# A second group norm whose sums come from accumulators instead of statistics instructions

## The diff under test

The two halves of a channel block's sum come from the accumulator of the residual addition. The sum of squares of (x1 + beta0) comes from one 128x1024 square on ScalarE with an accumulator; N x beta0, written once, completes the sum. The grouping matmul reads these 12 columns (`sum2`) with a matrix scaled once by SUBS / N, and the statistics and channel operations go. ScalarE's list gets the squares at four places in a stage.

```diff
-            stats_x1 ... bn_stats(st2[:, ct, h, :], x1[:, i, ct, h * HALF:(h + 1) * HALF])   (4 an image)
-            channel_x1 ... three operations on 128x8                                      (once an image)
+            def square_x1(c, i, ct):
+                act.wait_ge(*vec_x1(c, f"x1_{2 + ct}"))
...
+                nc.scalar.activation(junk2[:, :], x1[:, i, ct, :], ACT.Square, bias=beta0[:, ct:ct + 1],
+                                     accum_out=sum2[:, ct, 1, 0:1]).then_inc(act_gn2.sem, 1)
 # add_x, VectorE
-                                               ALU.mult, ALU.add).then_inc(vec_x1.sem, 1)
+                                               ALU.mult, ALU.add, accum_out=sum2[:, ot, 0, h:h + 1]
+                                               ).then_inc(vec_x1.sem, 1)
 # average_x1, TensorE
-                pe.wait_ge(*vec_gn2(c, "ex2"))
+                pe.wait_ge(*vec_x1(c, "x1_3"))
+                pe.wait_ge(*act_gn2(c, "sq1"))
...
-                nc.tensor.matmul(g2_ps, group, mv2[:, :, :, :].rearrange("p c s j -> p (c s j)"),
+                nc.tensor.matmul(g2_ps, group_n[:, :], sum2[:, :, :, :].rearrange("p c s j -> p (c s j)"),
 # ScalarE's list, one stage
                 if lp and cv:
                     finish(a - 2, 0, t - 2, 1)
                     finish(a - 2, 0, t - 2, 2)
+                if cv:
+                    square_x1(a, 0, 0)
...
                 if gn and not first:
                     norm_x(g, 0)
+                if cv:
+                    square_x1(a, 0, 1)
                 if lp:
                     pg_hi(p, 3)
...
                 if gn:
                     exps(g, 0, act_s0)
+                if cv and em:
+                    square_x1(b, 1, 0)
...
                 if cv:
                     pg_hi(a, 1)
+                    square_x1(b, 1, 1)
 # VectorE's list, one stage
-                if cv:
-                    dve.wait_ge(*vec_x1(a, "x1_2"))
-                    stats_x1(0, 0, 1)
                 if gn:
                     group_x(g)
                 if em:
                     normalise(t, 1)
                 if gn:
                     affine_x(g)
-                if cv:
-                    stats_x1(0, 1, 1)
                 if lp:
                     pg_lo(p, 2)
                 if em:
                     next_bases(t, 1)
                 if cv:
                     add_x(a, 0, 3, t - 1)
...
                 if lp:
                     pg_lo(p, 3)
-                if cv:
-                    dve.wait_ge(*vec_x1(a, "x1_3"))
-                    stats_x1(0, 2, 2)
-                    channel_x1(a)
                 if em:
                     soft_shift(t, 2)
...
                 if cv:
-                    dve.wait_ge(*vec_x1(b, "x1_3"))
-                    stats_x1(1, 0, 2)
                     pg_lo(a, 3)
-                    stats_x1(1, 2, 2)
                     mat_parts(a)
-                    channel_x1(b)
                 if cv:
                     uu_parts(a)
                     group_x1(b)
```

More of the change, by code:

```diff
@@ L153, in build @@
         gm1 = sb("gm1", [P, PC, 2])
-        st2 = sb("st2", [P, CT, 2, 6])
-        mv2 = sb("mv2", [P, CT, 2, SUBS])
-        ms2 = sb("ms2", [P, CT, SUBS])
+        junk2 = sb("junk2", [P, N], F16)
+        group_n = sb("group_n", [P, P])
+        sum2 = sb("sum2", [P, CT, 2, 3])
         gm2 = sb("gm2", [P, CT, 2])
@@ L210, in build @@
         n2_ps = ps[:, 1, 384:384 + K2]
-        g2_ps = ps[:, 6, 0:CT * 2 * SUBS]
+        g2_ps = ps[:, 6, 0:CT * 2 * 3]
         a_ps = ps[:, 6, :].rearrange("p (c o) -> p c o", c=CT)
@@ L220, in build @@
         ba_ps = ps[:, 7, P + C:P + C + CT]
-        GN_CHANNEL = ["mean", "msq", "ex2"]
         GN_GROUP = ["grp", "gsq", "gvar", "veps"]
@@ L259, in build @@
         vec_x1 = steps("vec_x1", ["x1_0", "x1_1", "x1_2", "x1_3"])
-        vec_gn2 = steps("vec_gn2", [f"bn{j}" for j in range(2 * CT)] + GN_CHANNEL + GN_GROUP
+        vec_gn2 = steps("vec_gn2", GN_GROUP
                         + ["gscale", "mshift", "gshift", "sig", "diag", "mres"])
         pool_gn2 = steps("pool_gn2", ["rstd", "x1l0", "x1l1"])
-        act_gn2 = steps("act_gn2", ["x1s0", "x1h0", "x1s1", "x1h1"])
+        act_gn2 = steps("act_gn2", ["sq0", "sq1", "x1s0", "x1h0", "x1s1", "x1h1"])
         act_l1 = steps("act_l1", ["ph0", "ph1", "ph2", "ph3"])
@@ L276, in build @@
         w2_loaded = ctx.enter_context(nc.semaphore("w2_loaded"))
-        pool_w = steps("pool_w", ["ones16", "sixteens", "quarters", "ones32", "minus_half", "tiny", "ident2"])
+        pool_w = steps("pool_w", ["ones16", "sixteens", "quarters", "ones32", "minus_half", "tiny", "ident2", "sum2"])
         act_w = steps("act_w", ["rsqrt", "csqrt"])
@@ L285, in build @@
             "ident16", "w1th", "w1tl", "b1s",
-            "ident2a", "ident2b", "rrec", "crec", "rf0", "rf1", "cf0", "cf1", "bm0", "beta0", "bm1", "wbs", "wbb", "const1",
+            "ident2a", "ident2b", "rrec", "crec", "rf0", "rf1", "cf0", "cf1", "bm0", "beta0", "nbeta", "groupn", "bm1", "wbs", "wbb", "const1",
             "w2s0", "w2s1", "w2h", "w2l", "wpgh", "wpgl",
@@ L400, in _ @@
             nc.gpsimd.memset(ident2[:, :, :], 0.0).then_inc(pool_w.sem, 1)
+            nc.gpsimd.memset(sum2[:, :, :, :], 0.0).then_inc(pool_w.sem, 1)
             pool.wait_ge(*pool_w(0, "minus_half"))
@@ L530, in x_hi @@
                 nc.scalar.activation(xh[:, k, 0:n], xs[:, k, 0:n], ACT.Copy).then_inc(act_xh.sem, 1)
+            def square_x1(c, i, ct):
+                act.wait_ge(*vec_x1(c, f"x1_{2 + ct}"))
+                if ct:
+                    act.wait_ge(*act_gn2(c, "sq0"))
+                elif exists(c - 1):
+                    act.wait_ge(*act_gn2(c - 1, "sq1"))
+                if not exists(c - 1):
+                    act.wait_ge(*vec_w(0, "nbeta"))
+                nc.scalar.activation(junk2[:, :], x1[:, i, ct, :], ACT.Square, bias=beta0[:, ct:ct + 1],
+                                     accum_out=sum2[:, ct, 1, 0:1]).then_inc(act_gn2.sem, 1)
             def norm_x1(c, i, ct):
@@ L653, in slot @@
                         x1_hi(a, 0, ct)
+                if cv and not em:
+                    square_x1(b, 1, 0)
                 if em:
@@ L773, in batch_norms @@
                 nc.vector.tensor_tensor(beta0[:, :], col("beta0"), beta0[:, :], ALU.subtract).then_inc(vec_w.sem, 1)
+                dve.wait_ge(*vec_w(0, "beta0"))
+                dve.wait_ge(*pool_w(0, "sum2"))
+                nc.vector.tensor_scalar(sum2[:, :, 0, 2], beta0[:, :], float(N), None, ALU.mult).then_inc(vec_w.sem, 1)
+                nc.vector.tensor_scalar(group_n[:, :], group, SUBS / N, None, ALU.mult).then_inc(vec_w.sem, 1)
                 nc.vector.tensor_tensor(const1[:, :], col("mean1"), colf[:, 1, :], ALU.mult).then_inc(vec_w.sem, 1)
@@ L805, in bias_rows @@
                 pair_of(bt[0][:, :], bt[1][:, :], cols[:, 0, COLS.index("bt"):COLS.index("bt") + 1], S_TH, ("bth", "btl"))
[L808 to L824, removed]
             def group_variance(v, img, gm, sq, gv):
@@ L844, in group_x1 @@
                 nc.vector.tensor_reduce(gm2[:, :, :].rearrange("p c s -> p (c s)"),
-                                        g2_ps.rearrange("p (c s) -> p c s", s=SUBS), AX_X,
+                                        g2_ps.rearrange("p (c s) -> p c s", s=3), AX_X,
                                         ALU.add).then_inc(vec_gn2.sem, 1)
@@ L1400, in average_x1 @@
             def average_x1(c, free):
-                pe.wait_ge(*vec_gn2(c, "ex2"))
+                pe.wait_ge(*vec_x1(c, "x1_3"))
+                pe.wait_ge(*act_gn2(c, "sq1"))
+                if not exists(c - 1):
+                    pe.wait_ge(*vec_w(0, "groupn"))
                 if free:
                     pe.wait_ge(*free)
-                nc.tensor.matmul(g2_ps, group, mv2[:, :, :, :].rearrange("p c s j -> p (c s j)"),
+                nc.tensor.matmul(g2_ps, group_n[:, :], sum2[:, :, :, :].rearrange("p c s j -> p (c s j)"),
                                  start=True, stop=True).then_inc(pe_gn2.sem, 1)
```

## The program it belongs to

```python
def _gn(v, G=32, eps=1e-05):          # group norm: 32 groups of 8 channels x 1024 points
    g = v.reshape(B_, G, C_ // G, H_, W_)
    m = jnp.mean(g, axis=(2, 3, 4), keepdims=True)
    s = jnp.var(g, axis=(2, 3, 4), keepdims=True)
    return ((g - m) / jnp.sqrt(s + eps)).reshape(v.shape)

def _L0_conv_ref(x, ...):             # x: (16, 256, 32, 32)
    x = conv1(x) + conv1_b
    for _ in range(3):
        z = softmax(x_t @ m);  z_ = z / (EPS + z.sum(axis=1));  m = _l2norm(xf @ z_, axis=1)
    out = conv2(relu(m @ z.T))
    return out * inv + (bn_beta - bn_mean * inv)

def _L1_conv_ref(x, ...):             # non-local block
    g_x, theta_x, phi_x = conv1x1(g), conv1x1(theta), conv1x1(phi)
    y = (theta_x @ phi_x / N) @ g_x
    return batch_norm(w @ y + w_b) + x

x = x + _L0_conv_ref(_gn(x), ...)
x = x + _L1_conv_ref(_gn(x), ...)     # the second group norm is this one
```

## Where the time went without the edit

| | |
|---|---|
| time, median of 3 | 698.26 us (694.34 to 701.34) |
| profiled execution, own time | 703.65 us |
| profiled execution, span | 701.8 us |
| TensorE matmul busy | 558.9 us (80%), 7434 instructions |
| VectorE busy | 543.7 us (77%), 1489 instructions |
| ScalarE busy | 381.2 us (54%), 612 instructions |
| GpSimd busy | 158.9 us (23%), 99 instructions |
| mean granted TensorE clock | 0.905 of full speed |

### One profiled run, no edit

One profiled execution on the slowest core, in us unless ns is written; L12 is line 12 of the kernel. 1 busy time (PEld: TensorE's weight loads), 2 busy tenths in 40 slices (PEclk: granted clock), 3 DMA queues, 4 the chain that ended last, 5 costly groups with the idle time before them and its releaser, 6 DMA issues. The chain is left out here.

```text
span 701.8 us, 19101 instructions
## 1 busy us (share of the span) xinstructions
PE 558.9 (80%) x7434; PEld 378.6 (54%) x7434; DVE 543.7 (77%) x1489; ACT 381.2 (54%) x612; POOL 158.9 (23%) x99
## 2 busy tenths in 40 slices
PE   0255557788988898878988699876988999889886
PEld 0145445555765665545665466654665667445543
DVE  5667678968899888976898588985899789867632
ACT  4416526753875387635775178643876343555342
POOL 1500400340224021602043020520234020320220
PEclk9985578888999999997999699997999999999999
DMA  6750470390039204930079002860058004111022
GB/s 249 108 193 2 82 220 2 92 270 1 2 126 225 104 2 150 184 154 3 2 206 276 5 2 81 175 228 4 3 160 173 32 2 152 61 61 61 6 84 91
DMA packets 80258, 70.74 MB, mean 101 GB/s; under 512 B 67616, under 2 KB 67616, under 8 KB 80032
## 3 DMA queue, kind: packets, MB, share of 16 engines
q1 hardware_dynamic: 80160, 69.39, 35.2%
HBM read 35.83 MB, written 16.78 MB: 75 GB/s over the span
## 5 line engine op out<-in xcount | busy, mean ns | idle before, releaser
L412 POOL TENSOR_TENSOR x_l<-x,x_h 128x1024 f16<-128x1024 f32 x32 | 68.9, 2154 | 110.7 <-ACT x_h L543 109.4
L430 POOL TENSOR_TENSOR x_l<-xs,x_h 128x1024 f16<-128x1024 f32 (+1 forms) x32 | 69.6, 2189 | 89.6 <-ACT x_h L530 89.6
L1011 DVE SCALAR_TENSOR_TENSOR pg_l<-ps,pg_h 128x512 f16<-128x512 f32 x64 | 43.7, 684 | 37.3 <-ACT pg_h L483 37.2
L535 ACT ACTIVATE x<-x,gshift,gscale 128x1024 f32<-128x1024 f32 x32 | 39.5, 1234 | 57.3 <-DVE gshift L869 57.3
L483 ACT ACTIVATE pg_h<-ps 128x512 f16<-128x512 f32 x64 | 38.0, 594 | 53.9 <-PE ps L1245 52.7
L1239 PE MATMUL ps<-wpg_h,x_h 128*128 128x256 f16 x256 | 63.3, 285 | 0.0
L1239 PE MATMUL ps<-wpg_l,x_h 128*128 128x256 f16 x256 | 62.8, 283 | 0.0
L1288 PE MATMUL ps<-zz,xt_l 128*128 128x32 f16 x768 | 24.8, 182 | 43.8 <-ACT zz L468 25.8
L1239 PE MATMUL ps<-x_h,a_h 128*128 128x512 f16 x128 | 50.1, 392 | 6.4 <-DVE a_h L1034 5.9
L493 ACT ACTIVATE ob<-ps,bias 128x512 f32<-128x512 f32 x32 | 21.9, 683 | 58.5 <-PE ps L1245 56.1
L1239 PE MATMUL ps<-rec_h,w2t_h 128*128 128x512 f16 x128 | 50.8, 397 | 1.1 <-DVE x L1003 0.6
(11 more groups left out here) (229 smaller groups left out, 1557.8 us busy)
## 6 DMA issues: line engine op xcount, KB each, us to landing
image<-x_dram SPq DMA_DIRECT2D x16, 1024.0 KB, 7.0
xres<-x_dram SPq DMA_DIRECT2D x16, 1024.0 KB, 7.4
out_dram<-pack SPq DMA_DIRECT2D x16, 512.0 KB, 6.4
out_dram<-ob SPq DMA_DIRECT2D x16, 512.0 KB, 3.1
pack<-pack_dram SPq DMA_DIRECT2D x1, 1280.0 KB, 11.5
pack<-pack_dram SPq DMA_DIRECT2D x1, 939.0 KB, 4.6
xt_h<-x_h SPq DMA_TRANSPOSE x16, 4.5
xt_l<-x_l SPq DMA_TRANSPOSE x16, 5.2
```

The lines of the kernel that those rows point to most:

```text
L412: nc.gpsimd.tensor_tensor(x1l[:, i, ct, :], x1[:, i, ct, :], x1h[:, i, ct, :], ALU.subtract).then_inc(pool_gn2.sem, 1)
L430: nc.gpsimd.tensor_tensor(xl[:, k, 0:n], xs[:, k, 0:n], xh[:, k, 0:n], ALU.subtract).then_inc(pool_gn1.sem, 1)
L535: nc.scalar.activation(x1[:, i, ct, :], x1[:, i, ct, :], ACT.Identity, bias=gshift2[:, ct:ct + 1], scale=gscale2[:, ct:ct + 1]).then_inc(a ...
L1011: nc.vector.scalar_tensor_tensor(pl[:, 2 * j:2 * j + 2, :].rearrange("p t c -> p (t c)"), ps[:, 4 + j % 2, :], S_PHI / (S_XN * S_W), ph[:, ...
```

## Expected

TensorE, busy 80% of the span, was taken to set the pace. Per stage 0.6 + 0.3 - 0.4 = 0.5 us gained, in 8 stages 4 us: 698.3 - 4 = 694 us, range 683 to 707.

## Timing with the edit

Slower: a run takes 1.0% more time than it did.

The changed kernel takes 706.59 us (median of 4 runs, 705.34 to 707.35) against 698.47 us before (694.34 to 701.34). The ratio is 1.0102, 95% interval 1.0061 to 1.0143: about 8 us slower. The forecast of 694 us was on the wrong side. The profiled execution of the kernel before was slower than its timed runs, so the two profiled executions lie 3.7 us apart and not 8.

A forecast was written before the change was run, and what follows sets the result against it.

The forecast's parts named there:

- the price of image a's squares: ScalarE's queue ahead of the third exponential: two squares, 2.5 us, use up slack and push the exponentials by 0.4 us.
- ScalarE's wait of 2.03 us for the probabilities: ScalarE after the third exponential: this wait, with 0.66 us before it, was slack for 2.5 us of squares.
- VectorE's relief ahead of the third softmax: VectorE before the third softmax: removing statistics ahead of the next bases brings the logits 0.6 us earlier per stage.
- the one statistics instruction ahead of the next bases: VectorE at 347.83 us: the only statistics instruction there said to delay the third softmax's logits, by 0.6 us.
- VectorE's 0.20 us idle before the maximum: VectorE before the third softmax: idles 0.20 us for the logits although two statistics instructions have just run.
- The 0.3 us at the end of the stage: VectorE at the phi-g product's split: two statistics instructions before it go, mostly hidden by its operands' splits; 0.3 us gained.
- The accumulator of the residual addition: Residual addition: its added accumulator is nearly free; even 0.1 us each would be 6 us, off the path.
- The slower side named ahead: ScalarE's second square waits for the last residual addition: 1.5 us late in 7 stages, about 709 us; over 1% slower: 0.21.

## Looking back

### Why the prediction was wrong

The changed kernel took 706.6 us against 698.5 us (ratio 1.0102, interval 1.0061 to 1.0143); 694 us had been forecast. The main cause is a collision of two engines outside the edited code. Two squares put ahead of the third softmax's exponentials on ScalarE (image a's) delay the input of GpSimd's subtractions. Before, one subtraction of 2.1 us ran across VectorE's probabilities and made two of them take 2.62 us instead of 0.76 us. After, two subtractions run across the next operation, the low part of the softmax weights, and that pair takes 4.19 us instead of 0.76 us in five of the eight stages. TensorE waits 3.04 us for it, where it had waited 1.74 us for the softmax before. From the third softmax to the next pair's first one a steady stage went from 22.2 to 24.5 us. Of these 2.3 us, 1.0 us is there without long subtractions too (18.4 to 19.4 us) and comes from ScalarE's longer list (0.8 us of it is gone, at 18.6 us, without image a's squares); the other 1.3 us is the larger collision.

The runs separate the parts. Each entry is a median time; the kernel before took 698 to 699 us in every group of runs:

| | with the long subtractions | with them cut to one column |
|---|---|---|
| kernel before | 698.5 us | 671.9 us |
| changed kernel | 706.6 us | 672.0 us |
| changed kernel, image a's squares cut to one column | 691.2 us | 664.5 us |

Down each column, the change without those squares gains 7.3 and 7.4 us. The squares cost 15.4 us in the left column and 7.5 us in the right one. The 7.9 us between those two prices is the measured loss of 8.1 us; medians of a few runs carry this sum to 2 or 3 us. Two runs that keep all work agree: with GpSimd made to start its subtractions after the third softmax, the changed kernel took 690.4 us and the kernel before 693.2 us, so it is no longer the slower one.

Point by point:

- The step that failed is the price of image a's squares. The prediction let 2.5 us of squares fill two waits of ScalarE (0.66 us for the logits, 2.03 us for the probabilities) and push the exponentials by 0.4 us, in all 3 us. The exponentials came 1.3 us later after the third maximum (1.2 to 2.5 us), and their sums 0.8 us later. Without long subtractions the squares cost 7.5 us in all, 0.8 us a steady stage in the stretch behind the third maximum (19.4 against 18.6 us). With them the same squares cost 15.4 us, 2.2 us a stage there (24.5 against 22.3 us).
- The misread row behind it is ScalarE's wait of 2.03 us for the probabilities, counted as slack. It was the collision itself, since the pair it waited for took 2.62 instead of 0.76 us: with the subtractions cut to one column in the kernel before, the same wait is 0.17 us.
- VectorE's relief ahead of the third softmax, 0.6 us a stage, came out at 0.7 us (the stretch from the second maximum to the third fell from 20.2 to 19.5 us), but not by the way that was named, so the agreement is luck. It was to come from the one statistics instruction ahead of the next bases, which was said to delay the logits; the logits were complete 19.4 us after the second maximum in both kernels. VectorE's 0.20 us idle before the maximum was read as a wait for them, but they had been complete for 0.8 us: VectorE's own list set the third maximum, with the two later statistics instructions and three channel operations in it, which the prediction took for harmless. The gain ended where the logits are complete.
- The 0.3 us at the end of the stage, where the product of phi and g is split, was worth nothing that shows. In the kernel before the split came 13.9 us after the first maximum in the stage that the prediction read, and 12.9 us in the other late stages; in the changed kernel it came at 12.9 us too, after a wait of 1.3 us for TensorE. The stretch to the next second maximum stayed as it was (37.2 and 37.3 us).
- That 0.6 + 0.3 us in 8 stages make 7.2 us, and the change without image a's squares gained 7.3 to 7.4 us, is a coincidence as well. In the profiled executions with small subtractions the late stages took 74.8 to 74.9 us in the kernel before and 74.6 to 74.8 us in the changed kernel without those squares; the gain lies in the second and third stages (58.4 to 55.1 us and 70.2 to 67.6 us). Why it lies there is open.
- The accumulator of the residual addition was taken as nearly free. The addition kept its 686 ns and a readout of 0.083 us was added, 5.3 us over 64; no run left it out alone.
- The slower side named ahead, about 709 us with the third softmax 1.5 us late, had nearly the right time and a lateness near the 1.3 us measured. Its mechanism, the second square waiting for the last residual addition, was not what happened: ScalarE idled 2.0 us before all 32 squares together. The prediction had no term for GpSimd at all.

The Trainium skill, page "SBUF — State Buffer", section "SBUF: two separate sides", describes the port pair that VectorE and GpSimd share as "an exclusive lock, not a bandwidth split": a VectorE operation that runs in a mode with two ports, or that has two SBUF inputs while the GpSimd operation reads SBUF, and the GpSimd operation exclude each other for a whole instruction. The trace agrees: the probabilities and the low part read two SBUF operands and each was held to the end of a subtraction, while the splits of PSUM results beside them kept their times (0.28 us for the 128x128 one). By that rule a later start of GpSimd moves the stall to another operation rather than shortening every one. The kernel with GpSimd held back agrees: there the ratio took 1.60 us instead of 0.20 us.

### What to carry to other kernels

When two instructions of one kind have very different durations, a mean in a table of groups hides a collision: look at what GpSimd runs beside the long ones before a wait behind them is called slack. Before an instruction is said to delay a result, compare the end of the last matmul that makes the result with the start of its reader. Work moved to an idle engine also moves when that engine hands over to a third one; follow that hand-over to the engine that shares something with the critical one. Here one wait that placed GpSimd's work was worth 16 us in the changed kernel and 6 us in the kernel before, against the 7 us that the change gained where image a's squares were left out.

### What the runs showed of the hardware

A GpSimd subtraction of 128x1024 (2.1 us) held some VectorE operations and not others. The probabilities and the low part (two SBUF inputs) were held. With one SBUF input, the 128x64 ratio (float32, and constants) took 1.60 us instead of 0.20 us, and the 128x1024 copy (float16) 1.24 us instead of 0.42 us. A reciprocal with one float32 SBUF input of the ratio's 128x64 shape kept 0.55 us although it started together with the subtraction, at 351.92 us in the changed kernel with GpSimd held back. GpSimd was held too: its subtraction that started while VectorE worked on the probabilities took 2.36 us instead of 2.12 us.
